# Weighted sums of gathered rows as matmuls, mix copies over 128 partitions, and the copy of transposed h on ScalarE

## The chip, the cores and the metric

One NeuronCore of a Trainium2 chip runs the whole program. The metric is the device time of one execution in microseconds. The kernel before took 6924.59 us (median of 3 runs, 6918.96 to 6933.77).

## The reference, cut to what matters

A batch of 64 images of 64 x 64 pixels goes through a tower, then through attention over each image's rows, then through a layer with product keys.

```
h = layer_norm(x @ fc0_w + fc0_b)                    # 32 channels a pixel
for i in range(4):                                   # Fourier layers, 24 x 12 modes kept
    h = spectral_conv(h, w1[i], w2[i]) + conv(h, conv_w[i]) + conv_b[i]
    h = layer_norm(h); h = gelu(h) if i < 3 else h
h = gelu(h @ fc1_w + fc1_b); h = gelu(h @ fc2_w + fc2_b); h = (h @ fc3_w + fc3_b)[..., 0]
h = layernorm(h + attention(h))                      # a token is a row of 64 pixels
# product keys: 8 heads, 16 picks a head and token out of 4096
q = h @ Wq / 8
w, ind = top16 over sums of two top-16 lists, softmax over the 16
k = sum over 16 picks of w * keys_table[ind]         # 64 wide, a head
v = sum over 16 picks of w * values_table[ind]
out = layernorm(h + causal_softmax(q k^T) v @ Wo)
```

All arithmetic is in float32.

## The kernel before, in words

**The tower** works in 8 groups of 8 images. A group has five stages (`stage("first")`, three of `"mid"`, `"last"`). The first four have a part of 16 steps with 9 more to drain (a step is 512 columns of pixels) and then a mode part in five pieces: `f3`, `mix`, `ts`, `hi`, `t3`. In a step TensorE runs `y_step` (lines 275, 283, 284), the transpose `t1_step` of the normalised pixels (296), the transpose `t2_step` of h (303) and the transform `w_step` (312). ScalarE squares and copies y (494, 497), writes h (504) and copies the transform's result (515). VectorE sums squares (623), scales (654), computes inverse roots and, in `t2_step`, copies the transposed h from PSUM to `pl` (662), which `w_step` reads two slots later. In the mode part the matmul results go to two pairs of PSUM banks; ScalarE empties the even ones and VectorE the odd ones. `mix` (425) has 6 chunks of 48 small matmuls, each chunk into two banks; a bank is emptied in four copies of 32 partitions (572 and 716) into `m2`. `ts` (437) has one matmul for each of 24 blocks of `m2` with the constant `cbd2`. The last stage has the three dense layers fc1, fc2, fc3 (336, 344, 356) and stores its rows to HBM.

**The token part** (class `Ffn`) works in tiles of 128 tokens, 4 to a group, 32 in all. A tile passes through three chains. `PRE` has the attention, the top-16 searches on VectorE and the picking of the final indices (1317, 1320, 1322); it ends with the index copy at 1325, which lets GpSimd start. The gathers follow: `pool_group` issues for each head (a unit) 16 indirect DMAs of 128 rows of 512 bytes, one for each pick, a key and a value side by side; two units fit in the buffer `gb`. Then come the weighted sums. ScalarE multiplies each gathered 128 x 128 block with its weight in `scale` (1194), in four parts of four, each part as soon as its gathers have landed; VectorE adds the 16 blocks in `fold` (1338) and `sum` (1344, 1348). `POST` has the attention over k and v.

**The order of the work** is fixed ahead of time. Each engine runs its own queue in order. `tile_events` gives each event of a tile a time in units of tiles; `timetable` puts it into one of 178 slots a group, which lie between the tower's steps (`slot_ends`, with `TIME` for the sums and `ROOM` for the rest), and every engine calls `slot()` at the same places. The sums of a tile stand between 0.13 and 1.16 tile times, the index chain of the next tile ends at 1.08. In group 2 and later the index chain ends in slots 5, 54, 97 and 141 of 178, and the last part of unit 0 in slots 11, 58, 105 and 149. All of the token part's matmuls use a single PSUM bank (bank 3). TensorE waits before each of them until the one before it has been read; a single semaphore `s_read` counts the reads.

## Time and profile before

| What | Value |
|---|---|
| median of the timed runs | 6924.59 us |
| profiled execution | 6917.17 us, its span 6915.3 us |
| TensorE matmuls busy | 4916.3 us, 71% |
| TensorE weight loads busy | 3840.7 us, 56% |
| VectorE busy | 4543.7 us, 66% |
| ScalarE busy | 3998.5 us, 58% |
| GpSimd busy | 4080.6 us, 59% |
| mean granted clock of TensorE | 0.765 |

Busy time is the time in which an engine has at least one instruction at work; all engines run beside each other. A float32 matmul in the code shows as two records. The granted clock is a share of 2.4 GHz: 1.00 is 2.4 and 0.50 is 1.2.

### The profile page before, as it was taken

To read this page: it belongs to the slowest core of one execution; us is meant where nothing else is said; L and a number is where in the kernel's file an instruction comes from. 1 tells how busy PE (TensorE), PEld (TensorE's weight loads), DVE (VectorE), ACT (ScalarE), POOL (GpSimd) and SP (SyncE) were. 2 spreads that over 40 slices of the span, in tenths; PEclk is the share of its full clock that TensorE was granted. 3 is DMA by queue.
4 is the path that set the end of the run, shared out by engine and by line. 5 is a ranking of instruction groups with operands and counts; after the bars stand their busy time and mean duration, and the time that the engine had idled before them with its cause. 6 is when DMAs were issued, how large, how long until landed. Compare 5 with 4: busy or idle time off the path is not lost.

```text
span 6915.3 us, 135962 instructions
## 1 busy us (share of the span) xinstructions
PE 4916.3 (71%) x44522; PEld 3840.7 (56%) x44522; DVE 4543.7 (66%) x14790; ACT 3998.5 (58%) x9660; POOL 4080.6 (59%) x4100
## 2 busy tenths in 40 slices
PE   8887778767786877877787778867788677861111
PEld 7864667366663766456663666546664566721111
DVE  5556777577775767576775777667775767764441
ACT  5554566755675656745666556755667456662322
POOL 0002667656674677746675666745776566757775
PEclk9897877867787878867788778867788677885555
DMA  1000222111221122212221222211221112211111
GB/s 40 22 15 28 58 67 64 46 53 56 62 62 42 56 62 61 58 48 57 60 64 41 58 64 60 58 40 55 61 63 55 51 55 60 62 37 51 52 52 42
DMA packets 182081, 362.74 MB, mean 52 GB/s; under 512 B 88000, under 2 KB 90048, under 8 KB 181184
## 3 DMA queue, kind: packets, MB, share of 16 engines
q0 software_dynamic: 131072, 268.70, 14.1%
q1 hardware_dynamic: 50256, 84.79, 3.9%
q8 instruction: 377, 6.18, 0.4%
q14 instruction: 376, 3.08, 0.2%
HBM read 351.10 MB, written 2.10 MB: 51 GB/s over the span
## 4 chain that ended last, share of the span: by engine, by line
PE 33%; DVE 27%; issue 14%; POOL 14%; ACT 11%; DMA 1%; DVEq 1%; ACTq 0%; SPq 0%; POOLq 0%
POOL ffn L1084 14%; PE psum L437 4%; PE psum L312 3%; DVE dk L716 3%; PE psum L425 3%; DVE ffn L1241 3%; PE psum L344 3%; PE psum L296 2%; PE psum L283 2%; ACT ffn L1194 2%; PE psum L447 2%; PE psum L407 2%; PE psum L284 2%; DVE ffn L1344 2%; DVE ffn L1320 2%
## 5 line engine op out<-in xcount | busy, mean ns | idle before, releaser
L1084 POOL DMA_INDIRECT ffn<-in_kv,ffn x4096 | 4080.4, 996 | 2797.9 <-issue 1860.8
L1194 ACT ACTIVATE ffn<-ffn 128x128 f32<-128x128 f32 x4096 | 1300.0, 393 | 823.3 <-DMA ffn<-in_kv,ffn 819.5
L623 DVE TENSOR_REDUCE ssq<-sq 128x16 f32<-128x512 f32 x640 | 437.3, 683 | 467.9 <-ACT yz L497 405.9
L296 PE MATMUL psum<-cst,yz 128*128 128x128 f32 x2560 | 455.5, 306 | 404.0 <-ACT h L504 231.5
L296 PEld LDWEIGHTS psum<-cst,yz 128*128 128x128 f32 x2560 | 322.3, 156 | 694.7 <-issue 404.6
L283 PEld LDWEIGHTS psum<-wconv,h 128*128 128x128 f32 x4096 | 532.2, 201 | 238.4 <-ACT yz L497 165.8
L283 PE MATMUL psum<-wconv,h 128*128 128x128 f32 x4096 | 591.0, 290 | 77.6 <-ACT yz L497 75.0
L494 ACT ACTIVATE sq<-psum 128x512 f32<-128x512 f32 x640 | 379.2, 592 | 420.6 <-PE psum L284 243.0
L312 PE MATMUL psum<-cst,pl 128*128 128x96 f32 x4096 | 578.3, 290 | 1.0 <-DVE pl L662 0.9
L312 PEld LDWEIGHTS psum<-cst,pl 128*128 128x128 f32 x4096 | 549.1, 209 | 5.3 <-issue 3.3
L425 PE MATMUL psum<-xg,wm 32*64 32x32 f32 x18432 | 487.6, 277 | 82.8 <-DVE dk L716 47.4
L284 PE MATMUL psum<-xg,cst 96*128 96x512 f32 x1024 | 543.6, 613 | 0.0
L425 PEld LDWEIGHTS psum<-xg,wm 32*64 32x64 f32 x18432 | 469.1, 204 | 120.6 <-issue 118.6
L1338 DVE TENSOR_TENSOR ffn<-ffn 128x1024 f32<-128x1024 f32 x256 | 313.1, 1223 | 295.1 <-ACT ffn L1194 285.9
L572 ACT ACTIVATE dk<-psum 32x192 f32<-32x192 f32 x768 | 373.3, 486 | 223.2 <-PE psum L425 198.9
L662 DVE COPY pl<-psum 128x512 f32<-128x512 f32 x512 | 351.1, 686 | 222.1 <-PE psum L312 219.0
L716 DVE COPY dk<-psum 32x192 f32<-32x192 f32 x768 | 366.9, 478 | 158.9 <-PE psum L425 122.7
L654 DVE TENSOR_TENSOR yz<-yz,rs 128x512 f32<-128x512 f32 x640 | 437.0, 683 | 4.0
L504 ACT ACTIVATE h<-psum,lnc 128x512 f32<-128x512 f32 x512 | 397.6, 777 | 70.0 <-PE psum L296 66.5
L497 ACT ACTIVATE yz<-psum 128x512 f32<-128x512 f32 x640 | 378.8, 592 | 0.0
L437 PE MATMUL psum<-cst,dk 128*96 128x64 f32 x1536 | 253.7, 368 | 162.7 <-DVE dk L716 132.3
L1176 ACT ACTIVATE ffn<-psum 128x512 f32<-128x512 f32 (+1 forms) x352 | 166.9, 474 | 340.4 <-PE psum L1130 76.7
(145 smaller groups left out, 8923.0 us busy)
## 6 DMA issues: line engine op xcount, KB each, us to landing
wm<-in_modes SPq DMA_DIRECT2D x192, 384.0 KB
ffn<-in_kv,ffn POOLq DMA_INDIRECT x4096
tower<-pl SPq DMA_DIRECT2D x512, 2.0 KB
h<-in_x SPq DMA_DIRECT2D x64, 48.0 KB
ffn<-in_consts SPq DMA_DIRECT2D x1, 1497.0 KB, 8.8
ffn<-tower SPq DMA_DIRECT2D x32, 32.0 KB
out<-ffn SPq DMA_DIRECT2D x32, 32.0 KB, 2.3
cst<-in_consts SPq DMA_DIRECT2D x1, 818.0 KB, 4.4
```

The source lines that it names most:

```text
L283: mm(y[:, j * P:(j + 1) * P], blk, w, start=(j == 0), stop=False, skip_group_check=True)
L284: last = mm(y, fwi[0:96, (r % 2) * P:(r % 2 + 1) * P], gi[0:96, at:at + BANK], start=False, stop=True, skip_group_check=True)
L296: last = nc.tensor.transpose(t_bank[:, j * P:(j + 1) * P], z[:, j * P:(j + 1) * P], ident)
L312: last = mm(a_bank[at % 2][:, j * 96:(j + 1) * 96], p[:, j * P:(j + 1) * P], fw, start=True, stop=True)
L425: last.append(mm(out, wm[rows, w0:w0 + 64], xs[rows, x0:x0 + 32], start=True, stop=True))
L437: last = mm(out[0:96, m * 64:(m + 1) * 64], m2[:, at:at + 96], cbd2, start=True, stop=True)
L504: A(pixel_run(h, i // 8, i), t_bank.rearrange("p (j x) -> p j x", x=P), fn, scale=lnc[:, 0:1], bias=lnc[:, 1:2]).then_inc(s_h, 1)
L623: V.tensor_reduce(ssq[:, b * 64 + (i % 4) * 16:b * 64 + (i % 4 + 1) * 16], sq[:, (i % 2) * BANK:(i % 2 + 1) * BANK].rearrange("p (a c) -> ...
L654: V.tensor_tensor(z, z, r, ALU.mult).then_inc(s_z, 1)
L716: last = V.tensor_copy(mix_dst(m2, n, part), mix_src(src, part))
L1084: self.nc.gpsimd.indirect_dma_start(out=self.gb[:, at:at + 128], out_offset=None, in_=self.d["kv"], in_offset=bass.IndirectOffsetOnAxis(ap ...
L1194: last = A(row, row, ACT.Identity, scale=self.wt[:, n * TOPK + k:n * TOPK + k + 1])
```

## The change

- **Weighted sums.** A gather instruction now fetches 8 tokens x 16 picks in place of 128 tokens x 1 pick. VectorE spreads the indices over 128 x 1024 (`spread`), TensorE turns them so that a partition is a pair of token and pick (`turn`, 8 matmuls), and VectorE copies them to `iu`. For each unit VectorE writes a masked weight block of 128 x 128 (`mask`), TensorE turns and places it with one matmul of 512 columns (`block`), ScalarE copies the result to `wb`, and TensorE makes the weighted sum out of the 16 gathered blocks with 16 matmuls of 32 x 128 in four column tiles (`sum`). ScalarE copies the result to `kv`. `scale`, `fold` and VectorE's `sum` are gone, and the four semaphores of a gathered unit are one.
- **Slots.** `mask` stands at 0.14 + u/8, `block` at 0.15 + u/8 and `sum` at 0.15 + (u+1)/8 of a tile. The index chain ends with `spread` and `turn`, in slots 5, 54, 97 and 141; the sum of unit 0 stands in slots 12, 59, 105 and 150. A sum and the block of the next unit but one or of the next unit mostly share a slot.
- **The bank's signals.** The matmul jobs of a group in the one bank are 148 and not 80, and the wait for a free bank goes to the signal of the job before.
- **Mix.** `m2` is six pieces of 768 columns; a bank is emptied in two copies of 128 partitions. `ts` has two matmuls for each block, added in PSUM, with a `cbd2` of 128 columns.
- **t2_step.** The copy of transposed h moves from VectorE to ScalarE, between `h_step` and `w_step`.

```diff
                 for m in range(4):
-                    at = n * 384 + m * 96
-                    last = mm(out[0:96, m * 64:(m + 1) * 64], m2[:, at:at + 96], cbd2, start=True, stop=True)
+                    for half in range(2):
+                        at = half * 384 + m * 96
+                        last = mm(out[0:96, m * 64:(m + 1) * 64], m2[n][:, at:at + 96],
+                                  cbd2[:, half * 64:(half + 1) * 64], start=(half == 0), stop=(half == 1))
...
+            def t2_step(i):                       # ScalarE; the one on VectorE is taken out
+                act.wait_ge(s_bF, bb + i + 1)
+                if i >= 2:
+                    act.wait_ge(s_aF, ab + a_wdft(i - 2) + 1)
...
+                A(pl[:, (i % 2) * BANK:(i % 2 + 1) * BANK], b_bank[i % 2], ACT.Identity).then_inc(s_bD, 1)
...
-                for part in range(4):
-                    done = A(mix_dst(m2, n, part), mix_src(src, part), ACT.Identity)
+                for half in range(2):
+                    done = A(mix_dst(m2, n, half), mix_src(src, half), ACT.Identity)
...
-        for p in range(PARTS):
-            events.append((0.13 + (u + (p + 1) / PARTS) / HEADS, "scale%d%d" % (u, p)))
-        events += [(0.15 + (u + 1) / HEADS, "fold%d" % u), (0.16 + (u + 1) / HEADS, "sum%d" % u)]
+        events += [(0.14 + u / HEADS, "mask%d" % u), (0.15 + u / HEADS, "block%d" % u),
+                   (0.15 + (u + 1) / HEADS, "sum%d" % u)]
...
+        elif kind == "turn":
+            pe.wait_ge(self.s_spread, t + 1)
+        elif kind[0:5] == "block":
+            pe.wait_ge(self.s_mask, t * HEADS + int(kind[5]) + 1)
+        elif kind[0:3] == "sum":
+            u = int(kind[3])
+            pe.wait_ge(self.s_gath[u % GB], t * (HEADS // GB * 256) + 256 * (u // GB + 1))
+            self.settled(pe)
+            pe.wait_ge(self.s_block, t * HEADS + u + 1)
...
+        elif kind == "turn":
+            for u in range(HEADS):
+                last = mm(b[:, u * 16:(u + 1) * 16], self.oh[:, u * P:(u + 1) * P], self.eighth, start=True, stop=True)
+        elif kind[0:5] == "block":
+            u = int(kind[5])
+            last = mm(b, self.wmask[:, (u % 2) * P:(u % 2 + 1) * P], self.place, start=True, stop=True)
+        elif kind[0:3] == "sum":
+            u = int(kind[3])
+            for n in range(4):
+                for q in range(4):
+                    at = 4 * q + n
+                    last = mm(b[32 * q:32 * q + 32, 0:P], self.wb[:, (u % 2) * 512 + at * 32:(u % 2) * 512 + at * 32 + 32],
+                              self.gb[:, (u % GB) * 2048 + at * P:(u % GB) * 2048 + (at + 1) * P],
+                              start=(n == 0), stop=(n == 3))
...
+        elif kind[0:5] == "block":                # ScalarE
+            act.wait_ge(self.s_full, f + 1)
+            A(self.wb[:, (u % 2) * 512:(u % 2 + 1) * 512], b, ACT.Identity).then_inc(self.s_block, 1)
+        elif kind[0:3] == "sum":
+            act.wait_ge(self.s_full, f + 1)
+            A(dst, b[:, 0:P].rearrange("p (w x) -> p w x", w=2), ACT.Identity).then_inc(self.s_ws, 1)
```

## Rows read from the trace of the kernel before

**Rows 1.** The page: busy us, share of the span, instructions.
```profile
PE 4916.3 (71%) x44522; PEld 3840.7 (56%) x44522; DVE 4543.7 (66%) x14790; ACT 3998.5 (58%) x9660; POOL 4080.6 (59%) x4100
```
**Rows 2.** The page: GpSimd's busy tenths in 40 equal slices.
```profile
POOL 0002667656674677746675666745776566757775
```
**Rows 3.** Timeline of GpSimd: start us, us, what, idle before and its releaser.
```profile
633.07 1.13 POOL L1084 DMA_INDIRECT ffn<-in_kv,ffn  x1 [632.62 <-issue]
...
6225.97 0.94 POOL L1084 DMA_INDIRECT ffn<-in_kv,ffn  x1 [43.21 <-DVE ffn L1325]
6227.21 0.94 POOL L1084 DMA_INDIRECT ffn<-in_kv,ffn  x1 [0.30 <-issue]
```
**Rows 4.** Windows: us; PE, PEld, DVE, ACT, POOL busy (instructions); PEclk, DMA share, GB/s.
```profile
15.90:571.00 555.10, 498.50 (x5181) 394.90 (x5181) 292.54 (x636) 307.05 (x566) 0.00 (x0) 0.90 0.06 19
571.00:633.00 62.00, 29.32 (x121) 22.32 (x117) 52.04 (x271) 16.24 (x29) 0.00 (x0) 0.59 0.08 24
3838.00:4640.00 802.00, 617.98 (x5566) 481.07 (x5566) 566.95 (x1850) 499.68 (x1211) 510.07 (x513) 0.78 0.20 56
6226.00:6390.00 164.00, 25.70 (x89) 19.34 (x89) 70.97 (x312) 47.78 (x154) 125.30 (x128) 0.50 0.19 52
6719.00:6880.00 161.00, 16.70 (x65) 13.68 (x65) 27.63 (x54) 46.59 (x150) 120.78 (x129) 0.50 0.19 53
```
**Rows 5.** Chain that ended last, 3838 to 4640 us: shares by line, as printed.
```profile
by line: issue 13.8%; POOL ffn L1084 8.3%; PE psum L437 4.0%; DVE dk L716 3.9%; PE psum L344 3.0%; DVE ffn L1241 2.9%; PE psum L425 2.8%; PE psum L312 2.6%; ACT ffn L1194 2.6%; PE psum L407 2.3%; PE psum L447 2.3%; DVE ffn L1344 2.1%; DVE y
```
**Rows 6.** Groups by line, whole span: busy us, mean ns, idle before, releasers.
```profile
L1194 ACT ACTIVATE ffn<-ffn 128x128 f32<-128x128 f32 x4096 | 1300.0, 393 | 823.3 <-DMA ffn<-in_kv,ffn 819.5
L312 PE MATMUL psum<-cst,pl 128*128 128x96 f32 x4096 | 578.3, 290 | 1.0 <-DVE pl L662 0.9
L572 ACT ACTIVATE dk<-psum 32x192 f32<-32x192 f32 x768 | 373.3, 486 | 223.2 <-PE psum L425 198.9 <-issue 16.8
L716 DVE COPY dk<-psum 32x192 f32<-32x192 f32 x768 | 366.9, 478 | 158.9 <-PE psum L425 122.7 <-issue 10.7 <-DVE ffn L1239 8.4
L662 DVE COPY pl<-psum 128x512 f32<-128x512 f32 x512 | 351.1, 686 | 222.1 <-PE psum L312 219.0 <-DVE ffn L1322 1.3 <-DVE ffn L1320 1.3
L1338 DVE TENSOR_TENSOR ffn<-ffn 128x1024 f32<-128x1024 f32 x256 | 313.1, 1223 | 295.1 <-ACT ffn L1194 285.9 <-DVE ffn L1258 1.1 <-DVE ffn L1239 1.1
L1344 DVE TENSOR_TENSOR ffn<-ffn 128x512 f32<-128x512 f32 (+1 forms) x512 | 285.8, 558 | 19.4 <-DVE ffn L1241 1.1
L1203 ACT ACTIVATE ffn<-ffn 128x128 f32<-128x128 f32 x256 | 98.8, 388 | 6.8 <-DVE ffn L1356 6.6
L1348 DVE TENSOR_TENSOR ffn<-ffn 128x128 f32<-128x128 f32 x256 | 76.9, 300 | 8.8
L1203 ACT ACT_TABLE_LOAD x21 | 26.9, 1283 | 0.4
```
**Rows 7.** Timeline of TensorE in a last stage and a mode part.
```profile
4459.14 1.16 PE L283 MATMUL psum<-wconv,h 128*128 128x128 f32 x8
4460.13 1.02 PE L284 MATMUL psum<-xg,cst 96*128 96x512 f32 x2
...
4464.76 0.11 PEld L356 LDWEIGHTS psum<-dk,cst 128*32 128x32 f32 x2 [0.81 <-issue]
4464.76 0.62 PE L356 MATMUL psum<-dk,cst 128*32 128x512 f32 x2
...
4465.23 0.60 PE L356 MATMUL psum<-cw,cst 128*32 128x512 f32 x2
...
4097.68 7.94 PE L437 MATMUL psum<-cst,dk 128*96 128x64 f32 x48 [6.34 <-DVE dk L716]
4106.21 8.20 PE L447 MATMUL psum<-cst,cw 96*128 96x256 f32 x24 [0.59 <-DVE cw L719]
```
**Rows 8.** Windows of a mode part of the first group, columns as in rows 4.
```profile
216.00:220.00 4.00, 4.00 (x28) 4.00 (x26) 0.42 (x1) 0.76 (x2) 0.00 (x0) 0.50 0.00 0
...
228.00:232.00 4.00, 3.06 (x17) 2.44 (x16) 1.59 (x2) 1.62 (x2) 0.00 (x0) 1.00 0.01 2
```

More of the change, by code:

```diff
@@ L105, in build @@
     xs = xg[:, 0:72 * 32]
-    m2 = dk[:, 0:6 * 8 * 48]
+    m2 = [dk[:, k * 768:(k + 1) * 768] for k in range(4)] + [xg[:, 2304 + k * 768:3072 + k * 768] for k in range(2)]
     gi = xg
@@ L714, in stage @@
             for n, src in odd("mix", N_MIX, B_MIX):
-                for part in range(4):
-                    last = V.tensor_copy(mix_dst(m2, n, part), mix_src(src, part))
+                for half in range(2):
+                    last = V.tensor_copy(mix_dst(m2, n, half), mix_src(src, half))
                 last.then_inc(s_bD, 1)
@@ L870 @@
        + ["B" + x for x in TOP] + ["best", "index"] + ["C" + x for x in TOP] + ["sub"]
-       + ["pick%d%s" % (n, x) for n in range(3) for x in ("eq", "mul", "sum")])
+       + ["pick%d%s" % (n, x) for n in range(3) for x in ("eq", "mul", "sum")] + ["spread", "turn"])
+SUMS = ["mask", "bloc", "sum0", "sum1", "sum2", "sum3", "sum4", "sum5", "sum6", "sum7"]
 JOBS = ["hT", "qkv", "att", "ctx", "res1", "h1T", "qpk", "sim0", "sim1",
-        "h1Tq", "qT", "kT", "s0", "s1", "pT0", "o0", "pT1", "o1", "oT", "res2"]
+        "h1Tq", "qT", "kT", "s0", "s1", "pT0", "o0", "pT1", "o1", "oT", "res2", "turn"]
+JOBS += ["block%d" % u for u in range(HEADS)] + ["sum%d" % u for u in range(HEADS)]
 POST = [("h1Tq", 1.0), ("qT", 1.1), ("kT", 1.35), ("s0", 1.45), ("s1", 1.55), ("expa", 1.83), ("pT0", 1.87),
@@ L922, in timetable @@
     for at, kind, tile in EVENTS:
-        sums = kind[0:4] in ("fold", "scal") or kind[0:3] == "sum"
+        sums = kind[0:4] in SUMS
         g, part = divmod(at, TILES * UNIT)
@@ L939, with own_signal @@
 TABLE = timetable()
+def own_signal(kind):
+    return kind in ("turn", "sim0", "sim1") or kind[0:3] == "sum" or kind[0:5] == "block"
 def slot_order(g):
-    slots, jobs, count = [[] for _ in range(SLOTS)], 0, 0
+    slots, jobs, reads, count = [[] for _ in range(SLOTS)], 0, 0, 0
+    before = None
     for s, at, kind, tile in TABLE:
+        if kind in JOBS:
+            free, before = before, (kind, tile)
         if s // SLOTS == g:
-            slots[s % SLOTS].append((kind, tile - TILES * g, jobs))
-            jobs += kind in JOBS
+            off = tile - TILES * g
+            if kind in JOBS:
+                back = None if free is None else (free[0], free[1] - TILES * g)
+                slots[s % SLOTS].append((kind, off, jobs, reads, back))
+                jobs += 1
+                reads += not own_signal(kind)
+            else:
+                slots[s % SLOTS].append((kind, off, None, None, None))
             count += links(kind)
-    return slots, jobs, count
+    return slots, jobs, reads, count
 ORDER_0, ORDER_1, ORDER_G, ORDER_T = slot_order(0), slot_order(1), slot_order(2), slot_order(GROUPS)
@@ L1019, in slots @@
     def slots(self, engine, event, g, order):
-        slots, jobs, count = order
-        first_job, first_link = self.bases(g)
+        first_job, first_read, first_link = self.bases(g)
         self.vbase, self.vn = first_link, 0
-        place = iter(slots)
+        place = iter(order[0])
         def slot():
-            for kind, off, job in next(place):
-                event(engine, TILES * g + off, off % TILES, kind, first_job + job)
-            if event == self.dve_event:
-                self.placed = self.vn
+            for kind, off, job, read, back in next(place):
+                t = TILES * g + off
+                if job is None:
+                    event(engine, t, off % TILES, kind, None, None, None)
+                else:
+                    free = None
+                    if back is not None:
+                        b_kind, b_tile = back[0], TILES * g + back[1]
+                        if b_kind == "turn":
+                            free = (self.s_idx, b_tile + 1)
+                        elif b_kind[0:3] == "sim":
+                            free = (self.s_sims, 2 * b_tile + int(b_kind[3]) + 1)
+                        elif b_kind[0:5] == "block":
+                            free = (self.s_block, b_tile * HEADS + int(b_kind[5]) + 1)
+                        elif b_kind[0:3] == "sum":
+                            free = (self.s_ws, b_tile * HEADS + int(b_kind[3]) + 1 + GB)
+                        else:
+                            free = (self.s_read, first_read + read)
+                    event(engine, t, off % TILES, kind, first_job + job, first_read + read, free)
         return slot
@@ L1259, in dve_event @@
             ins.then_inc(read, 1)
[L1260 removed]
+            dve.wait_ge(read, r + 1)
             self.settled(dve)
```

127 lines of the change are left out of this document (60 added, 67 removed).

## The prediction

> **What bounds the kernel now.** I read the busy line of the page first. No engine is full: TensorE 71%, VectorE 66%, GpSimd 59%, ScalarE 58% [rows 1]. So the next view is the share by stretch. GpSimd's slices are empty for the first 0.08 of the span and mostly at 0.4 to 0.7 behind it, in the last tenth too, where the tower is over [rows 2]. The gather rows say where the cuts are [rows 3]. The first gather starts at 633.07 us, when the first group of the tower (the eight-group convolution part) and the first tile's index chain are done; the first gather behind the last group starts at 6225.97. Between them lie seven further groups, (6225.97 - 633.07)/7 = 799.0 us each. Behind them, to the end of the span at 6915.3, lie 689.3 us. A gather is issued every 1.25 us, so a tile of 128 gathers needs at least 160 us; in the tail a tile takes 164, with TensorE busy only 25.70 of it [rows 4]. The tail is GpSimd's alone.
>
> A group needs only 4 x 164 = 656 us of GpSimd, 143 less than its 799. Nor is it the tower alone: the first group, with no token work beside it, takes 555.1 us from its first matmul to its end [rows 4]. So token work adds 244 us to a group. The chain from 3838 to 4640, one of these groups, has 8.3% GpSimd (67 us), 3.9% in the mix copies of L716 (31), 2.6% in ScalarE's scaling (21), 2.1% in the adds of L1344 (17) [rows 5]; it changes engine all the time. TensorE is idle for 802 - 618 = 184 us there, VectorE for 235 [rows 4].
>
> **The change, part by part.** The profiled execution took 6917.17 us for a span of 6915.3, which leaves 1.9 us outside; the median of the timed runs, 6924.59, is 7.4 above it. I sum against 6917.2 and add 7 at the end.
>
> *Weighted sums.* ScalarE loses 4096 scalings (1300.0 us busy), VectorE the folds: 313.1 + 285.8 and 256 adds of 0.3, together some 676 us [rows 6]. TensorE gets three new kinds of job, all in its own order and all through the one PSUM bank that the token work has. Per unit (one head of one tile, 256 in all):
> - a sum: 16 matmuls, which are 32 records since each float32 matmul is two, 128 columns each, on four column tiles of 32. L356 is of that kind: 8 records of 512 columns are done from 4464.76 to 4465.83, 1.07 us, against 1.02 for 2 records on the full array [rows 7]. The four tiles ran side by side. Eight rounds of 128 columns at L283's 0.13 a record give 1.1 us at 2.4 GHz, 2.2 at 1.2. If they did not run side by side it is 32 x 0.13 = 4.2; those are the ends, and I take 1.1 and 2.2, by the nearest row in form.
> - a block: one matmul of 512 columns, 2 records, 1.05 us like L284, 2.1 at 1.2 GHz.
> - per tile one turn, 16 records limited by weight loads like L312 (578.3/4096 = 0.14 a record [rows 6]): 2 to 4 us.
>
> By the slots in the code some 21 of 32 units of a group fall into the steps (clock near 1.0) and 11 into the mode stages (near 0.5): 21 x 2.15 + 11 x 4.3 + 8 = 101 us a group.
>
> The Trainium skill weighs against this (TensorEngine Tiling (Array Packing), Feature Incompatibilities): column tiling switches fast weight load off. Two of L356's loads take 0.11 us together and its matmuls start in the same hundredth [rows 7]; if each of the eight rounds waited for a load of 0.06 a sum would be 1.6 us and a group 16 us dearer.
>
> New waits: TensorE waits for the whole gather of a unit in place of ScalarE, then for ScalarE to empty the bank of the sum before the block behind it in the same slot can start. Behind these waits on TensorE stands the tower's next step, and all three other engines wait for that. Copying 128 x 128 takes some 0.32 us, by L1194's 1300.0 over 4096 [rows 6]; with the hand-over on either side 0.65, an estimate, x 28 pairs = 18 us a group. In three of four tiles the exponentials stand ahead of that copy in ScalarE's order: 98.8/32 = 3.1 us with two table loads of 1.28 [rows 6], some 6; TensorE can be most of a step ahead and loses perhaps 4: 12. Waits of this kind are not in the trace; below they could cost 0 if the tower's own slack takes them, above about 2 us each, 60 a group. I take 30.
>
> ScalarE gets 256 copies of 128 x 512 (0.59) and 256 small ones, VectorE 256 masks of 128 x 128 (0.3) and 32 products of 128 x 1024 (1.22), far less than they lose. The gathers stay 4096 of 128 rows, so GpSimd's work is the same. The pick order and SP's DMAs keep their places.
>
> *Mix copies.* L572 and L716 copy 32 x 192 in 486 and 478 ns [rows 6]; over 128 partitions I take the same for the same 192 elements, since L662 copies 512 elements on 128 partitions in 686. So each of the six banks of an engine is empty after 1 us and not 2. Where the stage is alone, TensorE bounds it and only the last copy shows: -1 us a stage. The price is in the next stage: 48 records of L437 become 96. 48 take 7.94 us, and L447 behind them 8.20 [rows 7]. In the first group's mode part the clock is at 0.50 from 216 to 220 us, in the middle of L437, and at 1.00 from 228, in L447, with TensorE at work all the while [rows 8]. If the clock comes back as long behind the start of L437 as there, the last fifth of the 96 records runs at twice the rate, 14.5 us in all (+6.5), and L447 wholly at the high rate, some 2.5 less. Net of the copy: +3 us a stage. Ends: -3, if the clock returns already in the mix stage, and +7 if it returns no earlier in the work.
>
> *Copy of transposed h.* L662, 351.1 us busy, goes from VectorE to ScalarE at about 0.59. Ahead of the w copy in ScalarE's order, it delays that by 0.6 us of a two-step lag: nothing while ScalarE has room, and it is idle for 302 of 802 us [rows 4]. If that cover went, 64 x 0.6 = 38 us a group.
>
> **The sum, two ways.** From below: tower alone 555 + 4 x 3 = 567; TensorE's old token work, 26 us a tile at the low clock [rows 4], some 17 in a group, 68; its new 101; the waits 30; the index chain between two groups, in which TensorE did 29 of 62 us [rows 4], 33; less half of TensorE's 57 idle us in the group alone, which fill: -28. That is 771. From above: 799, less what leaves the chain (31/2 + 21 + 17, and L1338 and L662, which I take at 14 each as they stand behind L1344: 82), plus 101 + 30 + 12 = 143, less 28 filled, less half of GpSimd's 67, since a tower that is later waits less for gathers: 799. The second leaves out that the rest of VectorE's chain work shrinks too. I take the middle, 785, 14 less than now.
>
> Prelude: 4 x 3 = +12. Seven groups: 7 x (-14) = -98. Tail: bound by the gathers. They are no shorter without the folds: the last tile, whose folds are all there, has them at the plain pace, 120.78 us for 129, while the 125.30 for 128 before it lie beside the index chain, which stays [rows 4]. Behind the last gather the sum and its copy, some 2.6 us, stand where a scaling, a fold and three adds stood: -1. So 6917 + 12 - 98 - 1 = 6830, and 6837 by the median: 1.3% faster.
>
> **The rivals.**
> 1. *TensorE becomes the bound and its waits are paid in full.* For: it is already the engine with the least idle time, every second new job waits for ScalarE or VectorE, and nothing is prefetched behind it. Against: 184 idle us a group. Place: steps 0 to 9 and the mode stages, where blocks and sums stand. Price: 567 + 68 + 101 + 33 + 60, nothing filled, = 829 a group, 7 x 30 = 210, in all 6917 + 12 + 210 - 1 + 7 = 7145. It decides from 797 a group on, 12 us above my 785, since the prelude has cost 12 in all by then. With column tiles one after the other (3.1 us a sum) it would be some 80 more.
> 2. *TensorE has more room than its busy time shows.* The weight loads are busy 481 of 802 us [rows 4]. If the new work goes almost whole into the idle 184 us, and the relief of VectorE and ScalarE counts in full, a group is 740: 6917 + 12 - 413 - 1 + 7 = 6522. Against: 656 us of gathers with a start for each group leave little below that. The Trainium skill reads it so (Perfetto Trace Analysis, Identifying the Most-Contended Engine): matmul busy share is a poor measure of the room on TensorE, the load share a better one.
> 3. *The gathers bind anyway.* The chain has POOL pieces in each group, and the copies and waits just move: 799 stays, 6917 + 12 - 1 + 7 = 6935.
>
> **How the numbers follow.** Forecast 0.38 (6710 to 6910 by itself), rival 1 0.37, rival 2 0.18, rival 3 0.07. 0.2% is about what a measurement of this kernel tells from no change. Faster: 0.38 + 0.18 = 0.56; the same 0.07; slower 0.37. The range goes from the upper part of rival 2, 6540, to rival 1 at its price, 7150.
>
> **What would show it.** L437: 96 records a stage in 14 to 15 us, the clock at 1.00 before it ends. The sum's 32 records in 1.1 to 1.6 us in the steps. First gather at 645. L1130-like token matmuls with idle ahead of them released by ScalarE's copy of a sum: if these waits add to over 60 us a group, rival 1. VectorE idle above 300 us a group, chain mostly TensorE. If a group's gathers stand at 4 x 164 with no gap, rival 2. Wrong outright if a group takes over 797 us.

## The result, and the profile after

The kernel after the change takes 7385.68 us (median of 4 runs, 7362.04 to 7408.2), the kernel before 6923.45 beside it (4 runs, 6918.96 to 6933.77). The ratio is 1.0665, with a 95% interval of 1.0629 to 1.0701: 6.7% slower, 462 us. I had forecast 6837, with 7150 as the upper end. The profiled execution took 7362.04 us, its span 7360.2.

First the busy line of the page and the shares of the chain of waits.

```profile
PE 5771.0 (78%) x55274; PEld 4404.7 (60%) x55274; DVE 3456.8 (47%) x13158; ACT 3071.0 (42%) x6204; POOL 3996.0 (54%) x4100
PE 61%; DVE 13%; issue 9%; POOL 8%; ACT 8%; DMA 0%; DVEq 0%; ACTq 0%; SPq 0%; POOLq 0%
```

VectorE lost 1087 us of work against [rows 1], ScalarE 928, and TensorE got 855. So the busy time of all engines together went down and the time went up. The same places as in [rows 3], in GpSimd's timeline:

```profile
664.74 1.07 POOL L1113 DMA_INDIRECT ffn<-in_kv,ffn  x1 [664.29 <-issue]
...
6661.03 0.94 POOL L1113 DMA_INDIRECT ffn<-in_kv,ffn  x1 [47.12 <-DVE ffn L1390]
```

The first gather starts at 664.7 (before 633.1: +31.6, forecast +12). A group takes (6661.0 - 664.7)/7 = 856.6 us (before 799.0: +57.6, forecast -14). From there to the end are 699.2 us (before 689.3: +9.9, forecast -1). The groups hold 403 of the 445 us. So the next view is one group: the window (columns as in [rows 4]), then its groups of TensorE instructions (busy, mean ns, idle before them with the releasers), then its waits in all (us, times, longest).

```profile
4094.00:4950.00 856.00, 710.61 (x6841) 544.66 (x6840) 423.39 (x1616) 378.12 (x765) 488.56 (x501) 0.80 0.19 50
```

```profile
L296 PE MATMUL psum<-cst,yz 128*128 128x128 f32 x308 | 50.0, 287 | 3.5 <-DVE yz L666 2.1 <-ACT h L506 1.3
L1197 PE MATMUL psum<-ffn 128*128 128x512 f32 x62 | 46.3, 837 | 49.6 <-DVE ffn L1402 29.3 <-ACT ffn L1247 20.3
L1203 PE MATMUL psum<-ffn 128*32 128x128 f32 x992 | 42.1, 322 | 16.3 <-DMA ffn<-in_kv,ffn 9.6 <-DVE ffn L1408 3.1 <-DVE ffn L1416 1.8
L1194 PE MATMUL psum<-ffn 128*128 128x16 f32 x64 | 10.9, 316 | 16.5 <-DVE ffn L1387 14.5 <-DVE ffn L1426 2.0
```

```profile
PE psum L1197 <- DVE ffn L1402: 29.3, 10, 10.3
PE psum L1197 <- ACT ffn L1247: 20.3, 21, 4.8
PE psum L1194 <- DVE ffn L1387: 14.5, 1, 14.5
PE psum L1203 <- DMA ffn<-in_kv,ffn: 9.6, 1, 9.6
```

L1197 is the block, L1203 the sum, L1194 the turn; L1402 is VectorE's mask, L1247 ScalarE's copy of a sum. The three new jobs are busy for 46.3 + 42.1 + 10.9 = 99.3 us. Ahead of them TensorE stands idle for 49.6 + 16.3 + 16.5 = 82.4. All of its idle time in the group is 856 - 710.6 = 145 us, less than the 184 of before [rows 4]: waits that it had elsewhere are gone, 53.2 us ahead of L296 from 3838 to 4640 in the kernel before, 3.5 here:

```profile
L296 PE MATMUL psum<-cst,yz 128*128 128x128 f32 x320 | 57.6, 309 | 53.2 <-ACT h L504 29.0 <-DVE yz L654 24.0 <-DVE h L668 0.2
```

What such a wait is can be seen in the timeline of a step of this group (start, us, engine and line, in brackets the idle time before).

```profile
4242.33 0.60 PE L303 MATMUL psum<-cst,h 128*128 128x128 f32 x4
...
4242.86 1.08 PE L1203 MATMUL psum<-ffn 128*32 128x128 f32 x32
...
4244.20 0.30 ACT L1247 ACTIVATE ffn<-psum 128x128 f32<-128x128 f32 x1
...
4245.65 0.23 DVE L659 SCALAR_TENSOR_TENSOR rs<-rt,rs 128x64 f32<-128x64 f32 x1
...
4246.07 0.69 DVE L635 TENSOR_REDUCE ssq<-sq 128x16 f32<-128x512 f32 x1 [0.19 <-DVE rs L659]
...
4246.68 0.68 DVE L666 TENSOR_TENSOR yz<-yz,rs 128x512 f32<-128x512 f32 x1
...
4247.27 0.28 DVE L1402 TENSOR_TENSOR ffn<-ffn 128x128 f32<-128x128 f32 x1
...
4247.66 1.30 PE L1197 MATMUL psum<-ffn 128*128 128x512 f32 x2 [3.72 <-DVE ffn L1402]
...
4248.75 1.92 PE L283 MATMUL psum<-wconv,h 128*128 128x128 f32 x8
```

TensorE ends its step and the sum at 4243.9. The mask needs only the weights of the tile, which have been there for long, and takes 0.28 us. But it stands in VectorE's queue behind the inverse roots (the last one at 4245.65), a sum of squares and a scaling, so it starts at 4247.27. This step is one kind of several: of the 214.9 us of all such waits (76 in the whole run), VectorE spends 88.0 in the top-16 searches of a later tile (L1291, L1293, L1295) and 23.6 in inverse roots. ScalarE's copy of the sum is done at 4244.5 and is not what TensorE waits for. Behind the block stands the tower's next step, L283, so the whole tower starts that step late. The rows behind the wait also ran at a lower clock; windows around it, columns as above:

```profile
4242.00:4244.00 2.00, 1.94 (x41) 1.50 (x39) 1.86 (x7) 1.91 (x4) 1.62 (x2) 1.00 1.00 385
...
4248.00:4250.00 2.00, 2.00 (x8) 1.44 (x7) 0.00 (x0) 0.60 (x1) 1.39 (x3) 0.61 0.14 33
4250.00:4252.00 2.00, 2.00 (x6) 1.02 (x5) 0.00 (x0) 0.00 (x0) 1.61 (x2) 0.54 0.23 64
```

The granted clock was 1.00 before the 3.72 us of idleness and mostly 0.50 for some four us behind it; the 8 records of L283 take 1.92 us there and 1.06 at 4240.14.

### The profile page after: what moved, and what is told of

It reads as the page before. It is cut to its first block, busy times and chain, and to the rows that moved or that the text cites. A ratio compares the mean times of both kernels' runs of the same rounds, so it can differ in the third digit from the quotient of the medians.

```text
span 7360.2 us, 153189 instructions
## 1 busy us (share of the span) xinstructions
PE 5771.0 (78%) x55274; PEld 4404.7 (60%) x55274; DVE 3456.8 (47%) x13158; ACT 3071.0 (42%) x6204; POOL 3996.0 (54%) x4100
## 4 chain that ended last, share of the span: by engine, by line
PE 61%; DVE 13%; issue 9%; POOL 8%; ACT 8%; DMA 0%; DVEq 0%; ACTq 0%; SPq 0%; POOLq 0%
POOL ffn L1113 8%; PE psum L438 6%; PE psum L283 6%; PE psum L312 5%; PE psum L284 5%; PE psum L425 5%; PE psum L1197 4%; PE psum L296 4%; PE psum L449 3%; PE psum L344 3%; PE psum L303 3%; PE psum L407 2%; PE psum L1203 2%; PE psum L275 2%; PE psum L336 2%
## 5 line engine op out<-in xcount | busy, mean ns | idle before, releaser
L1113 POOL DMA_INDIRECT ffn<-in_kv,ffn x4096 | 3995.8, 976 | 3328.6 <-issue 1943.2
L1203 PE MATMUL psum<-ffn 128*32 128x128 f32 x8192 | 366.9, 335 | 469.4 <-DMA ffn<-in_kv,ffn 420.4
L1197 PE MATMUL psum<-ffn 128*128 128x512 f32 x512 | 401.9, 878 | 373.7 <-DVE ffn L1402 214.9
L283 PEld LDWEIGHTS psum<-wconv,h 128*128 128x128 f32 x4096 | 540.2, 201 | 219.5 <-issue 117.0
L283 PE MATMUL psum<-wconv,h 128*128 128x128 f32 x4096 | 585.9, 288 | 46.4 <-ACT yz L499 45.8
L1203 PEld LDWEIGHTS psum<-ffn 128*32 128x32 f32 x8192 | 276.5, 133 | 554.1 <-issue 542.0
L284 PE MATMUL psum<-xg,cst 96*128 96x512 f32 x1024 | 546.0, 615 | 0.0
L296 PEld LDWEIGHTS psum<-cst,yz 128*128 128x128 f32 x2560 | 311.4, 148 | 324.9 <-issue 261.1
L425 PEld LDWEIGHTS psum<-xg,wm 32*64 32x64 f32 x18432 | 435.1, 190 | 107.8 <-issue 105.4
L425 PE MATMUL psum<-xg,wm 32*64 32x32 f32 x18432 | 456.0, 265 | 41.9 <-issue 20.5
L296 PE MATMUL psum<-cst,yz 128*128 128x128 f32 x2560 | 423.9, 291 | 28.9 <-DVE yz L666 17.8
L1241 ACT ACTIVATE ffn<-psum 128x512 f32<-128x512 f32 x256 | 152.9, 597 | 580.0 <-PE psum L1197 580.0
L525 ACT ACTIVATE pl<-psum 128x512 f32<-128x512 f32 x512 | 306.6, 599 | 173.8 <-PE psum L312 165.6
L1197 PEld LDWEIGHTS psum<-ffn 128*128 128x128 f32 x512 | 102.3, 250 | 453.4 <-issue 453.4
L1247 ACT ACTIVATE ffn<-psum 128x128 f32<-128x128 f32 x256 | 71.1, 278 | 704.3 <-PE psum L1203 701.3
```

What stands on the lines that cost most here:

```text
L283: mm(y[:, j * P:(j + 1) * P], blk, w, start=(j == 0), stop=False, skip_group_check=True)
L284: last = mm(y, fwi[0:96, (r % 2) * P:(r % 2 + 1) * P], gi[0:96, at:at + BANK], start=False, stop=True, skip_group_check=True)
L296: last = nc.tensor.transpose(t_bank[:, j * P:(j + 1) * P], z[:, j * P:(j + 1) * P], ident)
L425: last.append(mm(out, wm[rows, w0:w0 + 64], xs[rows, x0:x0 + 32], start=True, stop=True))
L1113: self.nc.gpsimd.indirect_dma_start(out=self.gb[:, at:at + 128], out_offset=None, in_=self.d["kv"], in_offset=bass.IndirectOffsetOnAxis(ap ...
L1197: last = mm(b, self.wmask[:, (u % 2) * P:(u % 2 + 1) * P], self.place, start=True, stop=True)
```

## The experiments

The change has three parts: **M**, the mix copies with the doubled time sums; **T**, the copy of transposed h; **S**, the weighted sums. Theory A: TensorE is the bound, and its added work is what is paid. Theory B: what is paid is the new waits in TensorE's order. "A group" is always the first gather of group 8 less that of group 1, over 7, read from GpSimd's timeline as above. Each run was timed beside the kernel before.

**e1 to e4: the parts.** Each is the kernel before with some of the change's diff and nothing else: M alone, T alone, S alone, T and S.

> The mix copies over 128 partitions and the doubled ts alone, everything else as before. Two theories of the 6.65% are told apart. Theory A: TensorE becomes the bound and its added work is paid nearly in full; the trace of the changed kernel has ts at 16.2 us a stage and not 8.5, 32 stages. Theory B: what is paid are the new waits in TensorE's order (turn, block, sum), which this kernel doesn't have. A: +7.7 a stage in the 4 stages without token work, and there less 1.5 for mix, so +25; in the 28 others +7.7 less some 3 to 5 for quicker copies of a mix part that VectorE holds up: +75 to +130; together 7020 to 7080. B: the stage has idle time to take it, 6930 to 6970.

> The copy of transposed h on ScalarE alone. VectorE had 1.9% to 2% of the chain there. A and B both expect a gain or nothing: VectorE loses 43.8 us a group of which 15.5 stood on the chain; ScalarE has room except for its waits on gathers, which would now hold the copy up too. A: 6840 to 6900. B: 6900 to 6925. Slower than 6940 would say that ScalarE's order was already on the path.

> The weighted sums as matmuls alone; mix, ts and the copy of h as before. A: TensorE gets 99 us a group of new work in 7 groups, less what VectorE and ScalarE give back on the chain (some 50 a group): +250 to +350, 7170 to 7270. B: nearly the whole loss is here, since all the new waits are: 7300 to 7380.

> The changed kernel with the mix copies and ts as before (one matmul a block, four copies a bank). A: TensorE is the bound, so the 7.7 us of ts count in all 32 stages, less the quicker mix: 7386 less 200 to 250, 7136 to 7186. B: 7386 less 60 to 120, 7266 to 7326.

| Run | us | ratio to before (95%) | first gather | a group | from there to the end |
|---|---|---|---|---|---|
| before | 6924 | | 633.1 | 799.0 | 689.3 |
| e1 M | 6993.87 | 1.0102 (1.0084 to 1.012) | 662.8 | 805.9 | 689.9 |
| e2 T | 6884.82 | 0.9946 (0.9928 to 0.9963) | 637.3 | 793.7 | 690.4 |
| e3 S | 7385.7 | 1.0676 (1.0658 to 1.0694) | 636.8 | 863.4 | 698.4 |
| e4 T and S | 7306.49 | 1.0559 (1.0541 to 1.0576) | 638.6 | 849.1 | 697.7 |
| after | 7385.68 | 1.0665 (1.0629 to 1.0701) | 664.7 | 856.6 | 699.2 |

S alone costs as much as the whole change; M costs 70 alone and 79 on top of the others; T gains 39 alone and 79 beside S. e3 came out 6 us above B's range and e4 within it, both far above A's; e1 fell between the two, e2 where A had it. Of the parts only T is worth having: e2 is 0.5% faster than the kernel before.

**e5 to e9: place and work.** The base is e4 (7306.5). e5 moves masks and blocks ahead in the order:

```diff
-        events += [(0.14 + u / HEADS, "mask%d" % u), (0.15 + u / HEADS, "block%d" % u),
+        events += [(0.07 + u / HEADS, "mask%d" % u), (0.10 + u / HEADS, "block%d" % u),
```

e6 takes the turn out of the even spacing of the index chain and puts it later; e8 is e5 and e6 together:

```diff
-        + [...] + ["spread", "turn"])
+        + [...] + ["spread"])
...
+    events.append((0.11, "turn"))
```

e7 (on e4) and e9 (on e5) cut TensorE's work, so that the weighted sums are incomplete, and leave every wait and copy:

```diff
-            last = mm(b, self.wmask[...], self.place, start=True, stop=True)
+            last = mm(b[:, 0:P], self.wmask[...], self.place[:, 0:P], start=True, stop=True)
...
-            for n in range(4):
+            for n in range(1):
```

> Base: the weighted sums on TensorE plus the copy of transposed h on ScalarE, with the old mix evictions (7306). Here each unit's mask stands 0.07 and its block 0.05 of a tile earlier in the order, so that VectorE has steps of time for the mask and block and sum do not meet in one slot. No work is added or removed. Theory A (the added TensorE work itself is what is paid): 7260 to 7330, no real change. Theory B (what is paid is TensorE standing in its own order for VectorE's mask, some 29 us a group, and for ScalarE's copy of a sum, some 20 us a group): 49 x 8 = 392 us less if all of it is on the path, half of it at least: 6920 to 7110; the waits of the block matmuls released by the mask fall below 8 us a group.

> Same base (7306). The turn of the indices moves 0.03 to 0.04 of a tile later than the product that feeds it (from the next event to 0.11), everything else stays. Theory A: 7290 to 7330. Theory B (TensorE's wait at the turn, some 17 us a group, stalls the tower's step queued behind it): 17 x 8 = 136 at most, 7180 to 7270, with the first gather at 645 to 655 instead of about 665. If the later gathers cost as much as the wait gives back: 7290 to 7320.

> Same base (7306). Leaves out three of the four rounds of each sum and 384 of the 512 columns of each block, so the sums are incomplete; every wait, copy, mask and gather stays. TensorE's new work falls from about 92 to 23 us a group, 550 us over eight groups. Theory A (work paid in full): 6760 to 6870. Theory B (the waits are paid, the work goes for the larger part into idle time): 7130 to 7250. In between, the share of the 550 that is saved is the share of the new work that is on the path.

> Same base (7306). Early masks and blocks and the later turn together. Theory A: 7250 to 7330. Theory B: the gains of the two add, 6850 to 7050.

| Run | us | ratio to before (95%) | a group |
|---|---|---|---|
| e5 early masks and blocks | 7072.56 | 1.0205 (1.0184 to 1.0226) | 822.6 |
| e6 late turn | 7311.96 | 1.055 (1.0529 to 1.057) | 853.7 |
| e7 less matmul work | 7281.88 | 1.0515 (1.0494 to 1.0536) | 848.0 |
| e8 e5 and e6 | 7284.91 | 1.0524 (1.05 to 1.0548) | 846.0 |

e7 rules out theory A for this order: with most of the new work gone, the time falls by 25 us, less even than B had (56 at least). The windows of one group, first e4, then e7, and of each the groups of one line of the tower and of the block:

```profile
4027.00:4876.00 849.00, 683.24 (x6707) 516.33 (x6706) 458.05 (x1691) 411.98 (x824) 497.70 (x512) 0.81 0.18 53
...
L284 PE MATMUL psum<-xg,cst 96*128 96x512 f32 x128 | 66.7, 602 | 0.0
L1196 PE MATMUL psum<-ffn 128*128 128x512 f32 x64 | 48.7, 853 | 54.7 <-DVE ffn L1401 35.9 <-ACT ffn L1246 18.8
```

```profile
4020.00:4868.00 848.00, 671.73 (x5928) 521.06 (x5927) 454.39 (x1686) 411.25 (x824) 501.26 (x512) 0.76 0.19 53
...
L284 PE MATMUL psum<-xg,cst 96*128 96x512 f32 x128 | 76.1, 680 | 0.0
L1196 PE MATMUL psum<-ffn 128*128 128x128 f32 x64 | 20.6, 417 | 70.0 <-DVE ffn L1401 48.4 <-ACT ffn L1246 21.6
```

The block is busy for 28 us less and the sum for 26 less (42.3 to 16.1). But the wait at the block grew by 15, and the granted clock fell from 0.81 to 0.76: L284, untouched, takes 76.1 us for 66.7, and L447 33.3 for 24.9. TensorE as a whole is busy for 12 us less, and the group is as long as in e4.

e5, which removes no work, gives 234 us. Its waits for masks are down to 10.2 us a group (I had under 8). e6 gives nothing and e8 loses e5's gain, where B had at least 36 and 256 us. The wait at the turn for the end of the index chain is gone in both (14.7 us a group in e4), but the gathers hang on the turn: in e6 TensorE waits 19.5 us a group at the sums for gathers to land, for 8.0 in e4. In e8 the gathers of a group start 77.8 us behind the last of the group before, in e5 55.1, and TensorE waits 29.4 us for masks, one of them for 17.4. Which of the two costs e8 the more isn't separated. So B was wrong on this wait: delaying its job doesn't remove it.

**e9 to e12: the two causes by themselves.** e10 makes the eight masks of a tile in one instruction, on top of e5 (e9 is above). e11 and e12 start from e2, which has none of the weighted sums: e11 gets the work and e12 the wait.

```diff
+    events.append((0.07, "mask"))                                     # e10: one mask event a tile
...
+            V.tensor_tensor(dst, row, mask, ALU.mult).then_inc(self.s_mask, 1)   # 128 x 1024
```

```diff
+        mm(b[:, 0:384], self.keys[:, 0:P], self.keys[:, 0:384], start=True, stop=True)   # e11, each token job
```

```diff
+        events.append((0.15 + u / HEADS, "meet%d" % u))               # e12
...
+            V.tensor_copy(self.met, self.iota[:, 0:16]).then_inc(self.s_meet, 1)      # VectorE
...
+            pe.wait_ge(self.s_meet, t * HEADS + int(kind[4]) + 1)                     # TensorE
```

> The early masks and blocks (7073), and again three of four rounds of each sum and 384 of 512 columns of each block left out. With the late masks the same cut of some 60 us of TensorE's time a group gave 25 us in all, because its other matmuls ran at a lower granted clock (0.76 for 0.81) and its waits for the mask grew. Theory B (waits in TensorE's order were the bound there): with most of these waits gone the work comes nearer to the path, 100 to 250 us less, 6820 to 6970. Theory C (the clock takes back what the work frees, wherever the waits are): within 60 us of 7073.

> The early blocks, and the eight masks of a tile made by one VectorE instruction of 128x1024 at the start of its sums, so that seven of eight blocks wait for no mask. Theory B: the remaining waits at the block released by the mask (10 us a group) go, 20 to 90 us less than 7073: 6980 to 7050. Theory C: 7050 to 7090.

> The kernel before with the copy of transposed h on ScalarE (6885), and in front of each of the 640 token jobs on TensorE one more matmul of 384 columns, into the part of the bank that the job then overwrites: some 100 us of TensorE's time a group, as much as the weighted sums bring, and no new wait, copy or mask. Theory A (work is paid in full): 7650 to 7700. Theory B (work goes mostly into idle time): 6900 to 7150. Theory C adds that the granted clock rises from 0.769 to 0.78 or more.

> The same base (6885), and at the place of each block (eight a tile) VectorE makes a copy of 16 columns and TensorE waits for it, with nothing else behind: the new wait without the new work. Theory B: TensorE loses at each its lead over VectorE, 0.5 to 1.5 us at 28 to 32 places a group: 100 to 350 us more, 6985 to 7235. Theory A: 6880 to 6920.

| Run | us | ratio to before (95%) | a group |
|---|---|---|---|
| e9 e5 with less work | 6991.16 | 1.0099 (1.008 to 1.0118) | 806.8 |
| e10 e5, masks at once | 6986.35 | 1.0094 (1.0066 to 1.0121) | 806.2 |
| e11 work alone | 7173.21 | 1.0366 (1.0344 to 1.0388) | 830.0 |
| e12 meeting alone | 7559.69 | 1.0917 (1.0899 to 1.0935) | 889.8 |

The meeting, with nothing behind it, costs 675 us, more than the whole change and far above B's 350. Part of that belongs to e12 alone: its base still has VectorE's folds, and in 248 of the 256 places the copy stands right behind one, so TensorE waits for that fold too. Two rows of VectorE and one of TensorE from e12:

```profile
4228.74 1.22 DVE L1347 TENSOR_TENSOR ffn<-ffn 128x1024 f32<-128x1024 f32 x1
4229.88 0.17 DVE L1341 COPY ffn<-ffn 128x16 f32<-128x16 f32 x1
...
4230.28 1.58 PE L275 MATMUL psum<-wx,h 32*128 32x128 f32 x8 [3.34 <-DVE ffn L1341]
```

Over the seven groups TensorE's waits for the copy are 1048 us, and for 254 of them VectorE is in a fold. The changed kernel has no folds, so 675 isn't the price of its masks.

The work alone costs 288, a little above the 265 that B gave it at most: 36 us a group for 90.2 us of added matmuls. TensorE's busy time in a group rose by 49 only (614.7 in e2, 664.0 in e11) and its idle time fell by 21; the granted clock went up from 0.78 to 0.81, so the other matmuls took less. e9 gains 81 on e5 where e7 gained 25 on e4, between B's range and C's: the work counts for more once the waits are fewer, and still not in full (the granted clock is 0.77 for 0.81 in the group). e10 takes 86 off e5, within B's range.

**e13 to e17: place alone.** e13 is e12 with VectorE's half earlier, 0.10 for 0.15, and TensorE's wait where it was (`join`); by the code it stands two or three slots ahead in 88% of the places. e17 puts it at 0.13, one slot ahead in 87% and in the same slot in 13%. e14 is e4 with only the masks at 0.07. e15 is the whole change with e10's order. e16 is e10 with the index chain of the three later tiles of a group 0.03 earlier and the turn at its old place.

```diff
+        events += [(0.10 + u / HEADS, "meet%d" % u), (0.15 + u / HEADS, "join%d" % u)]   # e13; e17: 0.13
```

> Base: the copy of transposed h on ScalarE alone (6885). The meeting run again (VectorE copies 16 columns, TensorE waits for it at the block's place; 7560), but VectorE's copy stands 0.05 of a tile, some 10 us, ahead of TensorE's wait in the order. If the price is TensorE's lead over VectorE, which a signal given that much earlier leaves alone: 6885 to 6960. If each wait of TensorE costs by itself, or VectorE's 256 more instructions do: 7200 to 7560.

> Base: weighted sums and the copy of transposed h (7306). Only the masks move 0.07 of a tile ahead; the block stays in one slot with the sum before it. With both moved: 7073. If the wait for the mask (36 us a group in the trace) is the whole price: 7060 to 7110. If the wait for ScalarE's copy of the sum (19 us a group) has a share in it by its size, a third: 7120 to 7180. If the pair of sum and block is what costs: 7250 to 7300.

> The whole change (7386) with early blocks and the masks of a tile made at once. In the version without the mix edit this went from 7306 to 6986, 320 less; if the parts add as before: 7386 - 320 = 7066, 7030 to 7090, still slower than before. If the longer time-sum stages of the mix edit were hidden only behind the waits that are gone now, more of them shows: 7090 to 7150.

> Early blocks and masks at once without the mix edit (6986); in the three tiles of a group that are not its first, the index chain on VectorE stands 0.03 of a tile earlier, while the turn on TensorE keeps its place, so that the two do not meet. The wait at the turn is 18 us a group, a part of it in the first tile, which keeps its order. If it is on the path: 20 to 90 us less, 6895 to 6965. If not: 6970 to 7000.

> The meeting run with VectorE's copy 0.02 of a tile ahead of TensorE's wait, which is one slot of the order in 87% of the places and none in 13% (same slot: 7560; two or three slots ahead: 6873; no meeting: 6885). If TensorE is never more than a slot ahead of VectorE, a slot covers it and the 13% are left: 675 x 0.13 = 90 more, 6960 to 6990. If its lead is about two slots, a half or more of the price is left: 7150 to 7350.

| Run | us | ratio to before (95%) | a group |
|---|---|---|---|
| e13 meeting 2 or 3 slots ahead | 6873.47 | 0.9929 (0.9913 to 0.9946) | 791.3 |
| e17 meeting one slot ahead | 6963.74 | 1.0049 (1.0032 to 1.0066) | 805.9 |
| e14 masks early, blocks not | 7141.54 | 1.0315 (1.0297 to 1.0332) | 826.8 |
| e15 whole change, e10's order | 7163.6 | 1.0336 (1.0306 to 1.0367) | 827.9 |
| e16 index chain earlier | 7108.79 | 1.0265 (1.0243 to 1.0287) | 822.0 |

The same 256 copies and the same 256 waits cost 675 us in the same slot, 79 one slot ahead, and nothing two or three slots ahead (e13 is 12 us below its range, e17 within its own). So a wait or a copy costs nothing by itself; the price is where VectorE stands in its queue. By the distance alone the 675 can't be read, as the earlier copies have also moved out from behind the folds (in e17's waits VectorE is in a fold for 5 us, in e13's for none). The windows and the largest waits for VectorE's copy (L1341), e12 and then e13:

```profile
4195.00:5093.00 898.00, 644.26 (x5564) 501.69 (x5564) 530.39 (x1818) 527.03 (x1272) 507.12 (x512) 0.76 0.19 50
...
PE psum L283 <- DVE ffn L1341: 52.9, 10, 7.7
PE psum L275 <- DVE ffn L1341: 36.8, 3, 16.9
PE psum L425 <- DVE ffn L1341: 24.4, 5, 9.4
```

```profile
4000.00:4790.00 790.00, 611.58 (x5528) 477.71 (x5528) 523.22 (x1797) 521.73 (x1264) 511.35 (x512) 0.78 0.21 57
...
PE psum L275 <- DVE ffn L1341: 11.2, 1, 11.2
PE psum L296 <- DVE ffn L1341: 3.4, 1, 3.4
```

Here the matmuls behind the wait are the tower's own (L283, L275, L425): these three lines wait for 114 us a group in e12, all lines for 152.

e14, in which only the masks move, gives 165 of e5's 234; the rest, near a third, comes with moving the blocks off the sums, as its share of the waits had it. Of the waits at e14's block:

```profile
PE psum L1196 <- ACT ffn L1246: 32.9, 31, 10.0
```

The wait for the mask is down to 0.7 us, from 35.9, and the wait for ScalarE's copy of the sum has gone up to 32.9, from 18.8. So it took over part of what the other had covered. What distance is enough can be read by setting the slots in the code beside the waits in the trace. In the kernel after, the mask stands in its block's slot at 106 blocks of the seven groups and one slot ahead at 118; TensorE waited for it at 49 of the first (108.7 us) and at 27 of the second (106.3 us). In e5 it is the same slot at 21 (14 waits, 9.8 us), one at 154 (12 waits, 51.6 us) and two at 49, where it never waited.

e15 gives 222 of the 320 that e10's order gives without M, 14 us above the upper end of the 7090 to 7150 that I had for more of M showing. M costs 79 on the late order and 177 on the early one; that a stage 8 us longer was partly hidden behind the waits is the likely reason, not a shown one. e16 loses 122 where I expected a gain; its first gather is at 647.4 for 642.2, and TensorE is busy for 687 us of 820 in a group, in e10 for 675 of 809. Why an earlier index chain costs that isn't settled.

**e18: the time sums.** M alone, with one of the two matmuls per output left out, so that half of the sum over the modes is missing.

```diff
-                    for half in range(2):
+                    for half in range(1):
```

> The mix edit alone (6994), with one of its two matmuls per output of the time-sum stage left out (48 records in place of 96), so half of the modes' sum is missing. If the doubled matmuls are the whole price: 6994 less 8 us in each of the 4 exposed stages of the prelude and less 7 to 8 us a group, 6994 - 32 - 50 = 6912, 6895 to 6925, about the kernel before. If the evictions of half as many instructions bring something by themselves, lower: 6860 to 6895. If the price lies elsewhere, in the mix stage: 6960 to 7000.

It took 6802.2 us, ratio 0.9813 (0.9792 to 0.9834), below every range I gave: a group 783.1, the first gather at 635.3. So M is a loss of 192 us by the doubled matmuls and a gain of 124 by the mix copies and the new places of `m2`. The two stages beside each other in the timeline of the first group: the kernel before, the kernel after, e18.

```profile
214.79 7.79 PE L437 MATMUL psum<-cst,dk 128*96 128x64 f32 x48 [2.33 <-ACT dk L572]
223.14 7.54 PE L447 MATMUL psum<-cst,cw 96*128 96x256 f32 x24 [0.56 <-issue]
```

```profile
221.51 10.47 PE L438 MATMUL psum<-cst,dk 128*96 128x64 f32 x64 [0.99 <-ACT xg L584]
231.78 5.33 PE L438 MATMUL psum<-cst,xg 128*96 128x64 f32 x32
237.66 8.84 PE L449 MATMUL psum<-cst,cw 96*128 96x256 f32 x24 [0.56 <-issue]
```

```profile
215.50 5.23 PE L438 MATMUL psum<-cst,dk 128*96 128x64 f32 x32 [1.17 <-ACT xg L574]
220.51 2.77 PE L438 MATMUL psum<-cst,xg 128*96 128x64 f32 x16
223.84 8.56 PE L449 MATMUL psum<-cst,cw 96*128 96x256 f32 x24 [0.56 <-issue]
```

96 records at the low clock take 15.6 us, 48 take 7.8. The clock stayed at 0.50 through all of them; windows of the stage behind, in the kernel before and then in the kernel after:

```profile
224.00:226.00 2.00, 2.00 (x6) 1.55 (x6) 0.00 (x0) 0.77 (x1) 0.00 (x0) 0.50 0.00 0
226.00:228.00 2.00, 2.00 (x8) 1.63 (x7) 0.80 (x1) 0.04 (x1) 0.00 (x0) 0.64 0.00 0
```

```profile
240.00:244.00 4.00, 4.00 (x11) 3.19 (x10) 0.80 (x1) 1.37 (x2) 0.00 (x0) 0.50 0.00 0
244.00:245.00 1.00, 1.00 (x4) 0.81 (x4) 0.19 (x1) 0.00 (x0) 0.00 (x0) 0.70 0.00 0
245.00:246.00 1.00, 1.00 (x6) 0.87 (x6) 0.61 (x1) 0.32 (x1) 0.00 (x0) 1.00 0.00 0
```

In both kernels the clock was still 0.50 some us into L447 (L449 after the change) and came back within it: from 0.50 to 1.00 between 226 and 228 us before, between 244 and 245 after. That is some 13 us behind the start of the time sums before and some 23 after.

## Why the prediction was wrong, step by step

**What held.** The new TensorE work: 101 us a group forecast, 99.3 measured. A sum in the steps: 1.1 us forecast, 1.08 measured at 4242.86, so its four column tiles ran side by side. The Trainium skill (TensorEngine Tiling (Array Packing), Feature Incompatibilities) states that column tiling and fast weight load exclude each other. This trace shows no cost of it: the 32 loads lie inside the 1.08, and the 1.6 that the prediction set beside it did not come. The wait of a block for ScalarE's copy of the sum: 18 forecast, 20.3 measured. The piece behind the last gather: -1 forecast, and 35.4 us against 36.5 measured.

**The step that failed most: the new waits, 30 us a group.** Measured: 82.4 ahead of the three jobs. My list had the sum and its copy (18) and the exponentials (12). It left out the mask. I counted VectorE's masks by their own length, 0.3 us each, "far less than they lose", and took no price for their place: the mask is in the slot of its block or one slot ahead, and TensorE must wait until VectorE, which is behind it in the order, has come that far. That is 29.3 us a group, and 14.5 more at the turn, which waits for the end of VectorE's index chain. e14 shows it for the masks themselves: 165 us less by moving them alone. e13 and e17 show that the wait is free, or nearly, once the producer stands far enough ahead.

**The length of the waits isn't their price.** Some of them replace others: in e12 TensorE waits for the copy for 152 us a group, and the group is 96 longer than in e2. After the change TensorE is busy for 93 us more in a stretch that is 54 longer (710.6 of 856, 618.0 of 802), so 39 us of its idle time are gone. My "-28 filled" was about right on its size and wrong on what it was worth: what went are waits for the tower (ahead of L296), and 82.4 us of new ones came beside it. In the step shown, the low clock stood behind the wait as well (0.61 and 0.54 after the 3.72 us); what that costs over a group isn't separated.

**The 82 us that were to leave the chain.** In the sum from above I took off 82 for scalings, folds and copies and half of GpSimd's 67. Those instructions did go, VectorE idles 856 - 423 = 433 us a group, and little came of it: TensorE waits for an instruction of VectorE or ScalarE to come up in its queue, and the relief of these engines left its place there as it was. Taking the middle of 771 and 799 rested on this.

**Rival 1** had the sign and half of the size: 829 a group against 856.6, that is +30 for +57.6, and 7145 against 7386. Of its two halves, TensorE's work as the bound fails in e7, where the time hardly moved with the work cut. That the waits are paid held, but for another wait: the sign named for it was over 60 us released by ScalarE's copy of a sum, and that is 20.3. The Trainium skill (Perfetto Trace Analysis, Identifying the Most-Contended Engine) calls the matmul busy share no good measure of how near TensorE is to its limit, and takes the share of the weight loads, with that of the arithmetic, instead. Here the load share rose from 56% to 60% and the matmul share from 71% to 78%. Rival 2, which I built on that room, gave 740 a group. Room there was, by e7, and it was of no use while the order made TensorE wait.

**Prelude (all that lies ahead of the first gather), +12 forecast, +31.6 measured.** M brings +29.7 of it by itself (e1). In the first group a stage's time sums went from 7.79 us to 15.6 (+7.8), where I had 14.5 with the last fifth at full clock; the stage behind it, which I had 2.5 us shorter, takes 8.84 for 7.54; and the copies' -1 did not show (e18: 635.3 for 633.1). The step that failed is the return of the clock, which I had put as long behind the start of the time sums as before. It came 23 us behind it and not 13, in L449, the stage in which it had come back before too.

**Mix copies in the groups** I had at no gain beyond -1 a stage. e18 puts them at 799.0 - 783.1 = 15.9 us a group. The likely reason, not tested apart, is that VectorE and ScalarE are relieved in the stage where they also have token work; the doubled matmuls take 22.8 back. **The copy of transposed h** was right in sign, and by size small: 5.3 a group where I had counted 14 on the chain; beside S it is 14.3. **The tail**: the gathers of its four tiles take 169.1, 166.4, 166.1 and 161.3 us for 164.3, 164.3, 163.8 and 159.5, 11 us in all, where I had them equal. More units take longer than the plain 19.7 us (21.5 to 24.2), and S has this alone (e3: 698.4 in all).

By the parts, a group is 799.0 + 64.4 (S) - 14.3 (T beside S) + 7.5 (M beside both) = 856.6. By the causes, from e2's 793.7: e4's 849.1 is 55.4 more, of which masks and blocks ahead give 26.5 back, masks at once 16.4, and 12.5 stay for the rest: the work and the waits that are left (17.7 a group at the turn in e10), less the relief. These are from the profiled executions; that of e4 is 24 us shorter than its median and that of e5 23 longer, so the medians give the first step more (234 us) and the second less (86). The exponentials' 12 aren't seen apart in any view.

## What to carry to other kernels

When a kernel's order is fixed ahead of time, price each new hand-over between engines by where the producer stands in its own queue at that moment and by what stands right ahead of it there, not by how long the produced thing takes: 256 copies of 16 columns cost 675 us in the consumer's own slot, behind a fold, 79 one slot ahead and nothing two or three slots ahead. An operand that depends on old data alone (here the weights of a tile) belongs in the queue slots ahead of its use, and all of a tile's at once if the buffer allows. And before calling an engine the bound because it is the busiest, take work out of it: here 54 us a group less work changed the time by 0.3%. Then do it again once the waits are gone: on e5 the same cut gave 81 us and not 25.

What stays open: a version with the weighted sums that beats e2 wasn't found (the best, e10, is 6986), e16's loss isn't explained, and the meeting wasn't run on a base without folds, which would give its price in the same slot cleanly. The version to keep is e2, 6884.82 us; e13, which is e2 with copies that serve nothing, is faster by 11 us, and their intervals overlap.

## What was unexpected of the hardware

- With work taken out of TensorE the granted clock was lower: 0.76 for 0.81 in a group (e7, e4), with the same 128 records of L284 at 76.1 us for 66.7. With work put in it was higher (e11: 0.81 for e2's 0.78).
- A pause of 3.72 us in a step at full clock was followed by rows at 0.61 and 0.54, so that 8 records took 1.92 us for 1.06.
- Time sums with twice the work ran at the low clock to their end: 96 records in 15.6 us. The clock came back some 23 us behind their start, before the change some 13, both times in the stage behind.
